# First attention: scores kept in PSUM, the row-maximum spread on ScalarE; second attention: input rows requested a step sooner

### Which function is being tuned?

```python
x = x + attn_a(layernorm(x)); x = x + ffn(layernorm(x))
x = x + attn_b(layernorm(x)); x = x + ffn(layernorm(x))

# attn_a, 16 heads of 16: band of +-2 tokens, token 0 as query and as key
scores = einsum('bhid,bhjd->bhij', q, k) / sqrt(D)
scores = where(local_mask | glob, scores, -1e9) + pos_bias
scores = where(scores < 0.0, -1e9, scores)      # a row with no score left becomes the mean
probs  = softmax(scores); ctx = einsum('bhij,bhjd->bhid', probs, v)

# attn_b: causal scores times a gate per head, softmax, values
attn = softmax(where(causal, -1e9, q @ k.T / scale) * head_gates)
```

### Which lines change?

In the first attention `s7` is no longer an SBUF tile but the columns 0 to 447 of the PSUM bank itself: the bias is added in place, and maxima, subtraction, masks and ScalarE's exponential of token 0's row read PSUM. The column maxima `mx` and the two small matmuls use the next 64 columns of that bank. The spread of the row maximum goes from VectorE to ScalarE. Both small matmuls get a second wait each: `row_max` also waits for the subtraction (`e_in`), `row_sum` also for the masking of the exponentials (`half_ok`).

In the second attention the rows of batch 1 are requested ahead of the steps, and step k requests batch k+2 instead of k+1, behind its `m` and residual transfers. The buffer stays single: each request waits until the batch before it is normalised.

```diff
         xT = sb("xT", [P, DC, SEQ])
         x2T = sb("x2T", [P, DC, SEQ])
         cT = sb("cT", [P, DC, SEQ])
-        s7 = sb("s7", [P, OFF + 2, PT])
         e6 = sb("e6", [P, OFF + 1, PT])
         pT = sb("pT", [P, SLOTS, PT])
         sm = sb("sm", [P, 3, PT])
...
         p_w = ps("p_w", [P, DC, 512])
         p_s = ps("p_s", [P, 512])
         p_o = ps("p_o", [P, 512])
+        SW = (OFF + 2) * PT
+        s7 = p_s[:, 0:SW].rearrange("p (o t) -> p o t", t=PT)
+        mx = p_s[:, SW:SW + PT]
+        tops, total = p_s[:, SW:SW + PIECES], p_s[:, SW + PIECES:SW + PIECES + 1]
...
                     last = A(by_piece(pv[:, c, s, :])[:, :, u, :], p_b[:, :, s * PT:(s + 1) * PT], ACT.Copy, scale=scale)
                 last.then_inc(pv_act, 1)
 
+            def spread(b):
+                act.wait_ge(top_ok, b + 1)
+                A(rp[:, :], piece_of, ACT.Copy, scale=rw[:, 0:1]).then_inc(piece_ok, 1)
+
             def exponentials(b):
                 act.wait_ge(e_in, b + 1)
                 A(e6[:, :, :], e6[:, :, :], ACT.Exp).then_inc(e_out, 1)
...
                 if live(s):
                     keys(s, 0)
                 if live(s - 1):
+                    spread(s - 1)
                     exponentials(s - 1)
                     exponentials0(s - 1)
                 if live(s):
...
             by_tok = lambda a: a.unsqueeze(2).to_broadcast([P, BT, EXPERTS])
             by_exp = enum.unsqueeze(1).to_broadcast([P, BT, EXPERTS])
             by_tile = lambda a: a.rearrange("p (t e) -> p t e", e=EXPERTS)
-            mx, den = sm[:, 0, :], sm[:, 1, :]
+            den = sm[:, 1, :]
             each = lambda a: a.unsqueeze(1).to_broadcast([P, OFF + 1, PT])
             over = lambda a: a.rearrange("p o t -> p t o")
 
...
             def scores(b):
 
                 dve.wait_ge(s_ps, b + 1)
-                ch.then(V.tensor_tensor(s7[:, :, :], p_s[:, 0:(OFF + 2) * PT].rearrange("p (o t) -> p o t", t=PT), band, ALU.add))
-                ch.mark(V.tensor_reduce(rw[:, 0:1], s7[:, OFF + 1, :], AX.X, ALU.max))
+                ch.then(V.tensor_tensor(s7, s7, band, ALU.add))
+                V.tensor_reduce(rw[:, 0:1], s7[:, OFF + 1, :], AX.X, ALU.max).then_inc(top_ok, 1)
                 ch.then(V.tensor_reduce(one(mx), over(s7[:, 0:OFF + 1, :]), AX.X, ALU.max))
-                V.tensor_scalar(rp[:, :], piece_of, rw[:, 0:1], None, ALU.mult).then_inc(piece_ok, 1)
                 ch.mark(V.tensor_scalar(pT[:, S_MEAN, :], mx, 0.0, 1.0 / SEQ, ALU.is_lt, ALU.mult))
                 ch.then(V.tensor_scalar(den, mx, 0.0, None, ALU.max))
                 V.tensor_tensor(e6[:, :, :], s7[:, 0:OFF + 1, :], each(den), ALU.subtract).then_inc(e_in, 1)
...
             def row_max(b):
 
                 dve.wait_ge(max_ps, b + 1)
-                ch.then(V.tensor_reduce(rw[:, 1:2], p_s[:, 0:PIECES], AX.X, ALU.max))
+                ch.then(V.tensor_reduce(rw[:, 1:2], tops, AX.X, ALU.max))
                 ch.mark(V.tensor_scalar(rw[:, 2:3], rw[:, 1:2], 0.0, 1.0 / SEQ, ALU.is_lt, ALU.mult))
                 V.tensor_scalar(rw[:, 3:4], rw[:, 1:2], 0.0, -1.0, ALU.max, ALU.mult).then_inc(m0_ok, 1)
 
             def weights(b):
 
                 dve.wait_ge(e_out, b + 1)
-                ch.then(V.scalar_tensor_tensor(flat(e6), flat(s7[:, 0:OFF + 1, :]), 0.0, flat(e6), ALU.is_ge, ALU.mult))
+                V.scalar_tensor_tensor(flat(e6), flat(s7[:, 0:OFF + 1, :]), 0.0, flat(e6), ALU.is_ge, ALU.mult).then_inc(half_ok, 1)
+                dve.wait_ge(half_ok, b + 1)
                 ch.then(V.tensor_reduce(one(den), over(e6[:, :, :]), AX.X, ALU.add))
                 ch.then(V.scalar_tensor_tensor(den, pT[:, S_MEAN, :], float(SEQ), den, ALU.mult, ALU.add))
                 ch.then(V.reciprocal(den, den))
...
             def row_weights(b):
                 dve.wait_ge(sum_ps, b + 1)
                 dve.wait_ge(part_ok, b + 1)
-                ch.then(V.scalar_tensor_tensor(rw[:, 5:6], rw[:, 2:3], float(SEQ), p_s[:, 0:1], ALU.mult, ALU.add))
+                ch.then(V.scalar_tensor_tensor(rw[:, 5:6], rw[:, 2:3], float(SEQ), total, ALU.mult, ALU.add))
                 ch.then(V.reciprocal(rw[:, 5:6], rw[:, 5:6]))
                 V.tensor_scalar(pT[:, S_ROW, :], e0[:, :], rw[:, 5:6], rw[:, 2:3], ALU.mult, ALU.add).then_inc(p_ok, 1)
 
...
 
             def row_max(b):
                 pe.wait_ge(piece_ok, b + 1)
-                mm(p_s[:, 0:PIECES], same_head, rp[:, :], start=True, stop=True).then_inc(max_ps, 1)
+                pe.wait_ge(e_in, b + 1)
+                mm(tops, same_head, rp[:, :], start=True, stop=True).then_inc(max_ps, 1)
 
             def row_sum(b):
                 pe.wait_ge(part_ok, b + 1)
-                mm(p_s[:, 0:1], same_head, rw[:, 4:5], start=True, stop=True).then_inc(sum_ps, 1)
+                pe.wait_ge(half_ok, b + 1)
+                mm(total, same_head, rw[:, 4:5], start=True, stop=True).then_inc(sum_ps, 1)
 
             def broad(b, f):
 
...
                 if c >= XC:
                     sp.wait_ge(mean_used, c - XC + 1)
                 sp.dma_start(xc[:, c % XC, :, :], x_v[:, c * CH:(c + 1) * CH, :]).then_inc(loaded[c % XC], 16)
-            sp.dma_start(xb[:, :, :], x_v[:, 0:BT, :]).then_inc(xb_in, 16)
+            def rows_in(k):
+                wait(sp, staged, BT * k)
+                sp.dma_start(xb[:, :, :], x_v[:, BT * k:BT * k + BT, :]).then_inc(xb_in, 16)
+
+            rows_in(0)
             sp.wait_ge(bsplit, 1)
             sp.wait_ge(const, 6)
             for i in range(3):
                 sp.dma_start(bias3[i:i + 1, :], bpart[0:1, i, :]).then_inc(bias_in, 16)
 
             def step(k, par, proj=True, s=True, t=True, fin=True):
-                if proj and k < BATCH - 1:
-                    sp.wait_ge(staged, BT * (k + 1))
-                    sp.dma_start(xb[:, :, :], x_v[:, bass.ds(BT * (k + 1), BT), :]).then_inc(xb_in, 16)
                 if t:
                     sp.wait_ge(mt_ok, k - 1)
                     for i in range(3):
...
                                      mT[i % 2 * 64:i % 2 * 64 + 64, i // 2, :]).then_inc(m_in, 16)
                 if fin:
                     sp.dma_start(xr[:, :, :], x_v[:, bass.ds(BT * (k - 3), BT), :]).then_inc(xr_in, 16)
+                if k < BATCH - 2:
+                    rows_in(k + 2)
                 if proj:
                     sp.wait_ge(q_parts, k + 1)
                     sp.dma_start(w_view[par], qp[:, :, :, :].rearrange("p i j n -> p (i j) n")).then_inc(parts_out, 16)
...
             sp.wait_ge(free_ok, 1)
             for par in range(2):
                 sp.dma_start(ks[KR:KM, par, :, :].rearrange("p h (i n) -> p (h i) n", n=P), ones_b[0:3, :].unsqueeze(1).to_broadcast([3, HEADS * BT, P])).then_inc(ones_in, 16)
+            rows_in(1)
             steps(step)
             sp.wait_ge(x_out, 16 * BATCH)
 
```

More of the change, by code:

```diff
@@ L220, in stage_a @@
          var1, sd1, sh1, xs1_ok, xt_ps, xt_ok, k_ps, k_ok, v_ps, v_ok, q_ps, first_ok, row_ok, prod_ok,
-         s_ps, e_in, e_out, piece_ok, max_ps, m0_ok, e0_out, part_ok, sum_ps, p_ok,
+         s_ps, e_in, e_out, top_ok, half_ok, piece_ok, max_ps, m0_ok, e0_out, part_ok, sum_ps, p_ok,
          pb_ps, pv_dve, pv_act, ctx_ok, c0_ok, o_ps, x1_ok, var2, sd2, sh2, xs2_ok, xt2_ps, xt2_ok,
@@ L225, in stage_a @@
              "var1 sd1 sh1 xs1_ok xt_ps xt_ok k_ps k_ok v_ps v_ok q_ps first_ok row_ok prod_ok "
-             "s_ps e_in e_out piece_ok max_ps m0_ok e0_out part_ok sum_ps p_ok "
+             "s_ps e_in e_out top_ok half_ok piece_ok max_ps m0_ok e0_out part_ok sum_ps p_ok "
              "pb_ps pv_dve pv_act ctx_ok c0_ok o_ps x1_ok var2 sd2 sh2 xs2_ok xt2_ps xt2_ok "
```

### Where does the old version spend its time?

The page is one execution under the profiler, slowest core; times in us unless marked ns, Lnnn a source line. Parts: engine busy times, 40 slices in busy tenths (PEclk is TensorE's granted clock), DMA queues, the critical chain, the costliest instruction groups (busy, mean ns, idle before and its releaser), DMA issues. The chain is left out here.

```text
span 2879.9 us, 38301 instructions
## 1 busy us (share of the span) xinstructions
PE 2496.7 (87%) x14146; PEld 1577.2 (55%) x14146; DVE 1520.9 (53%) x3751; ACT 940.2 (33%) x1614; POOL 859.7 (30%) x781
## 2 busy tenths in 40 slices
PE   6888888748999996657999999999998585999998
PEld 3344444335666664324666666666665473666665
DVE  5999898842222222644656666566665262222221
ACT  4555555420101010203444554444444370101010
POOL 2456555650111111042233232342330053111111
PEclk9999888868999998858999999999999657999999
DMA  9000000013323233256655666556661462232321
GB/s 260 15 24 35 32 27 26 30 52 123 126 94 125 95 124 97 75 103 91 117 96 105 115 98 111 105 90 125 103 103 39 135 246 84 101 118 100 114 96 51
DMA packets 224166, 274.23 MB, mean 95 GB/s; under 512 B 20679, under 2 KB 203717, under 8 KB 224018
## 3 DMA queue, kind: packets, MB, share of 16 engines
q1 hardware_dynamic: 206790, 236.21, 34.7%
q0 software_dynamic: 12592, 33.26, 3.2%
q10 hardware_dynamic: 4636, 2.79, 0.3%
HBM read 180.04 MB, written 92.67 MB: 95 GB/s over the span
## 5 line engine op out<-in xcount | busy, mean ns | idle before, releaser
L1938 DVE TENSOR_REDUCE b_mneg<-b_p_s 128x1 f32<-128x512 f32 (+3 forms) x1024 | 417.0, 483 | 72.0 <-PE b_p_s L2110 71.9
L1812 ACT ACTIVATE b_pt<-b_p_t 128x512 f32<-128x512 f32 (+1 forms) x512 | 340.1, 703 | 274.6 <-PE b_p_t L2122 274.6
L2109 PE MATMUL b_p_s<-b_ks,b_qs 96*128 96x512 bf16 (+3 forms) x1024 | 242.9, 312 | 25.1 <-DMA b_ks<-parts 25.1
L2121 PE MATMUL b_p_t<-b_qs,b_ks 99*128 99x512 bf16 (+3 forms) x1024 | 234.2, 303 | 17.9 <-ACT b_suf L1801 10.8
L1000 PE MATMUL m_p_h<-m_xeT,m_w 128*128 128x512 f32 x512 | 224.7, 597 | 4.4 <-DMA m_w<-in_L_ffn_w 4.4
L1009 PE MATMUL m_p_y<-m_w,m_hT 128*128 128x256 f32 x1024 | 225.0, 380 | 1.6 <-issue 0.8
L1451 PE MATMUL n_p_y<-n_w,n_hT 128*128 128x256 f32 x1024 | 225.0, 380 | 1.6 <-issue 0.8
L1442 PE MATMUL n_p_h<-n_xeT,n_w 128*128 128x512 f32 x512 | 224.4, 597 | 0.9 <-DVE n_xeT L1336 0.9
L1009 PEld LDWEIGHTS m_p_y<-m_w,m_hT 128*128 128x128 f32 x1024 | 193.2, 190 | 30.9 <-issue 5.3
L1451 PEld LDWEIGHTS n_p_y<-n_w,n_hT 128*128 128x128 f32 x1024 | 193.2, 190 | 30.9 <-issue 5.3
L2110 PE MATMUL b_p_s<-b_mask_s,b_ident_b 128*128 128x128 bf16 x1024 | 193.4, 226 | 0.0
(11 more groups left out here) (388 smaller groups left out, 4461.8 us busy)
## 6 DMA issues: line engine op xcount, KB each, us to landing
m_w<-in_L_ffn_w SPq DMA_DIRECT2D x32, 1024.0 KB, 8.4
n_w<-in_L_ffn_w SPq DMA_DIRECT2D x32, 1024.0 KB, 8.4
parts<-b_qp SPq DMA_DIRECT2D x16, 1536.0 KB, 6.0
b_qs<-parts SPq DMA_DIRECT2D x192, 128.0 KB, 4.6
b_ks<-parts SPq DMA_DIRECT2D x192, 128.0 KB, 7.3
rows<-a_zero SPq DMA_DIRECT2D x16, 520.0 KB, 12.1
m_xe<-rows SPq DMA_DIRECT2D x16, 520.0 KB, 3.5
n_xe<-rows SPq DMA_DIRECT2D x16, 520.0 KB, 3.6
```

The lines of the kernel that those rows point to most:

```text
L1812: nc.scalar.activation(pt[:, g, lo:hi], p_t[:, :, :].rearrange("p a n -> p (a n)")[:, lo:hi], ACT.Exp).then_inc(exp_ev, 1)
L1938: red = lambda i, src: V.tensor_reduce(to(i), src, AX.X, ALU.max, negate=True)
L2109: mm(p_s[:, m, lo:hi], query(i), keys(i), start=True, stop=False, skip_group_check=True)
L2121: mm(p_t[:, bank, lo:lo + SEQ - j * P], key(j), queries(j), start=True, stop=False, skip_group_check=True)
```

### How fast was the old version?

| | |
|---|---|
| median of three runs | 2865.64 us (2863.68 to 2867.27) |
| the profiled execution's own time | 2881.61 us |
| its span | 2879.9 us |
| VectorE busy, 80 to 650 us (first attention) | 487.09 of 570 us |
| TensorE busy there | 451.88 us |
| TensorE busy, 1150 to 2080 us (second attention) | 817.51 of 930 us |
| mean of the add of the bias table, PSUM to SBUF, 128x448 (L508) | 618 ns |
| mean of the masking of the exponentials, 128x384 (L526) | 550 ns |
| mean of the routing's 128x16 add, SBUF to SBUF (L583) | 517 ns |

### Did it help?

Change in run time: -2.9%.

The kernel with the change took 2779.47 us (median of four runs, 2777.32 to 2786.23), the kernel before on the same chip 2864.66 us (2856.69 to 2867.27). The ratio is 0.9711, 95% interval 0.9685 to 0.9737: faster by 85 us. The profiled execution had 2777.32 us and a span of 2775.6 us.

The account below looks back on a forecast made before the run. The prediction took VectorE and TensorE, waiting in turn, to bound the first attention and TensorE the second: 2866 - 38 - 42 = 2786 us, between 2752 and 2822 us.

Parts of the forecast that it names:

- The term of the second attention: Second attention: requesting rows a step ahead returns 42 us of the 45.8 us TensorE waits.
- that of the first: First attention: shortening VectorE's queue returns 38 us, of at most 66 us of TensorE's waits.
- Step 1: First attention: subtraction and spread end with GpSimd's additions; the change takes 3.8 us a batch, 60 over 16, from VectorE's queue.
- Step 2: First attention: the routing's small add may stand in the subtraction's place, row maximum waits; 38 of 66 us counted.
- Step 3: First attention: TensorE waits 40.0 us for the routing and 26.2 us for the spread; at most 66 us return.
- Step 4: Second attention: ScalarE waits 208.0 us for late rows, mostly slack; 42 of 45.8 us on TensorE's path return.
- three waits of TensorE: Second attention: context copy 17.2 us, GpSimd's values 17.8, suffix copies 10.8 once; 45.8 us together.
- The way to the other side: PSUM operands double roughly 3 us of score instructions, ScalarE reloads its function table, its casts wait: about 2885 us; slower 0.03.

Follow-up runs that it names:

- the first part alone: Kernel before with only the first-attention edits: scores and maxima in PSUM, spread on ScalarE; second attention as before; 2828.48 us, ratio 0.9853.
- ten runs with one hole of 4.1 us: Kernel before with only the spread moved to ScalarE, scores and maxima still in SBUF; median 2892.96 us, ratio 1.0053.
- ten with one of 2.6 us: Kernel before with only scores and maxima moved to PSUM, spread still on VectorE; median 2855.75 us, ratio 0.9932.

### Why was the prediction right?

Forecast were 2786 us, measured 2779.47. The direction, the two places and the sum held. The term of the second attention (42 us) was small; that of the first (38) lies inside what was measured, but it was not worked out, and TensorE's clock was left out.

**The main cause.** The 85 us come from two independent places: in the first attention two VectorE instructions no longer stand until an addition of GpSimd ends (the subtraction fell from 2584 to 557 ns), and in the second ScalarE no longer waits for its rows (208.0 us became 3.2). With the earlier rows alone, the second attention fell from 1203.3 to 1146.0 us of the profile; added to a kernel that already had the first part, they took it from 1197.4 to 1146.9, so 50 to 57 us. With the scores in PSUM and the spread on ScalarE alone, the first attention ended 36 to 48 us sooner, by which of two profiles of the old code is taken. These are single executions, and the old code's time varies with TensorE's clock: 39 later runs of it on two chips took 2859 to 2901 us, so the four runs of it behind the 85 us lie at its fast end. Compared with the old code's runs at the same mean granted clock, an estimate from spans and clocks of all runs, the earlier rows alone gave 41 to 52 us, the first part alone 33 to 40, and both 78 to 84.

**Step 1: two VectorE instructions are long because GpSimd is adding at that moment, and the change takes 3.8 us a batch from the queue.** Right, and shown. With GpSimd's additions started later and no other edit, the spread fell from 1772 to 231 ns and the subtraction from 2585 to 558, both still on SBUF operands. In the change the subtraction takes 557 ns.

**Step 2: some of it is given back, because another SBUF-only instruction will stand in their place: 38 of at most 66 us counted.** Right in kind, wrong in the instruction named. The routing's small add, 128x16, was named; it stayed at 463 ns (517 before). Two small scale instructions behind it now stood until GpSimd's later additions ended, from 387 to 1197 ns and from 415 to 1331. So VectorE reached the masking of the exponentials 1.84 us sooner in a steady turn (the work on one batch), not 3.8. TensorE's idle time in such a turn fell from 5.0 to 3.1 us, and a turn with a granted clock of 0.95 went from 34.4 to 32.4 us. Sixteen turns at 2.0 us are 32 us, near the 33 to 40 at like clock. The 28 us held back from 66 were a guess that no row gave, so that 38 came so near is partly luck.

**Step 3: TensorE gets back at most the 40.0 us and 26.2 us that it waited.** Incomplete. These waits became 9.9 and 12.6 us, and a new one of 18.1 us appeared: the matmul of the row sum waits for the masking, which the change adds, since the masks now read the bank that this matmul writes. What the forecast left out is that TensorE's clock is at stake too: in the profiled run of before the logits of several turns midway took 3.57 us at the lower clock, in the one after the change 1.85. With matmuls that fill TensorE's idle stretches, and nothing else, no turn of the profile took 37.5 us any more and the kernel was 0.4% faster; most turns stayed at 34.4 us. The clock is therefore part of the gain against a run of the old code with many turns at the lower clock, about 12 us by the two profiles of that code, and not the rest.

**Step 4: the second attention gives 42 of 45.8 us.** With the input rows requested a step sooner, 42 us of three waits of TensorE were to come back. The mechanism was right: ScalarE's wait for the rows fell from 208.0 to 3.2 us, and the three waits went. The term was mis-sized: 50 to 57 us by the profiles. By the starts of the steps in the two profiles, the twelve steady ones fell from about 60.4 to 57.3 us, 37.5 us in all where 35.0 had been added up. The step that had waited 10.8 us once for the suffix copies fell by 16.0 us (73.0 to 57.0): in the 43 us behind that idle stretch the granted clock was 0.90, against 1.00 in the same work after the change (third number from the end of each line, before and after).

```profile
1327.00:1370.00 43.00, 39.96 (x392) 24.87 (x391) 29.89 (x73) 21.80 (x33) 17.95 (x11) 0.90 0.50 86
```

```profile
1265.00:1304.00 39.00, 36.70 (x398) 23.42 (x397) 29.80 (x73) 21.78 (x34) 15.06 (x10) 1.00 0.55 98
```

Here the idle stretch cost its own length and then a slow stretch behind it. The size of this varies: in the five other profiles with the old second attention the step took 68.6 to 74.2 us.

**The way to the other side** did not happen: on PSUM the bias add took 627 ns (618 before), the masking 547 (550) and the column maximum 556 (816). ScalarE's spread took 0.31 us and needed no function table of its own.

### What carries over to other kernels?

An instruction whose mean is far above others of its size stands rather than works: lay the other engine's timeline beside it and see which end coincides with its end. Where several instructions of a queue can be held by the same neighbour, curing one passes the hold to the next one; here, with the spread's move alone the kernel became 0.5% slower, with PSUM alone 0.7% faster, and with both 1.5%. So count a cure from when the queue reaches what the other engine waits for, and from that engine's idle time, not from what the cured instruction loses. Where TensorE can fall to its lower clock behind a long idle stretch, add that to the stretch's price, and compare runs at like clock.

### What did the runs show of the hardware?

VectorE's additions and products of two SBUF tensors, and its scaling of several SBUF columns, were held until GpSimd's running addition ended, even at 128x4 (0.39 and 0.42 us on average before, 1.20 and 1.33 after, 0.17 where no addition ran); the same with a PSUM operand, reductions, reciprocals and a scaling of one column (0.15 us) ran through an addition without being held. The Trainium skill, SBUF — State Buffer, section "Who interferes with whom", says that the two engines share a port pair as an exclusive lock, which whoever comes first holds for the whole instruction, and that a VectorE instruction with at most one SBUF input, outside its two-port modes, does not contend. The trace agrees with the second half: 2585 ns with two SBUF inputs against 557 with one, both beside an addition. The spread has one tensor input in SBUF and was held all the same (1772 ns); no run shows in which mode it ran.

The same code can run at either of TensorE's levels, 1.2 or 2.4 GHz: with holes of 1.6 and 2.4 us in a turn the logits took 3.57 us in one profile and 1.93 in another, and the kernel before spread over 2857 to 2901 us. In the change, with holes of 0.7 and 1.6 us, the four runs lay within 9 us. So did ten runs with one hole of 4.1 us, nearly always at the lower clock behind it, and ten with one of 2.6 us, whose profile shows both levels.

A maximum over strided columns was faster from PSUM to PSUM (556 ns) than from SBUF to SBUF (816), which I had not expected. It was not a hold: with GpSimd's additions moved away the one in SBUF still took 807 ns.

The Trainium skill, PSUM — Partial Sum Buffer, section "PSUM bank collisions raise a hardware error", says that two engines may not use one bank in the same quadrant (32 partitions) at a time, whichever bytes they touch; no run here shows it, and it fits the two waits that the change adds.
